# Grouped-query attention inside a four-layer kernel: one engine for the shift, the exp after the transposes, weight projections placed later

## The diff under test

GpSimd subtracts the maximum in all eight rounds. TensorE transposes the shifted scores, and ScalarE's exp reads the bank with the transposed scores and writes the probabilities, one instruction of 128 x 512 a round. The exps before the transposes and the copies after them are gone, on ScalarE and on VectorE. The pieces of layer 2's keys and values stand later in TensorE's program, and their copies out of the banks later in ScalarE's and VectorE's. Piece 13 goes into the last two steps of the first cross-attention. In layer 0 the projection of pair 2 stands ahead of the first transposes. The ring's order of release follows.

```diff
@@ -62,8 +62,9 @@
 WIDTH = {"l1_b": 640}
 
 RELEASED = ["l0_qk0", "l0_qk1", "l0_v0", "l0_qk2", "l0_v1", "l0_qk3", "l0_qk4", "l0_v2", "l0_qk5", "l0_qk6",
-            "l0_v3", "l0_qk7", "l2_k00", "l2_v00", "l2_k01", "l2_v01", "l0_wo", "l2_k02", "l2_v02", "l1_a", "l2_k03",
-            "l2_v03", "l2_k10", "l2_v10", "l2_k11", "l1_b", "l2_v11", "l2_k12", "l2_v12"]
+            "l0_v3", "l0_qk7", "l2_k00", "l2_v00", "l0_wo", "l2_k01", "l2_v01", "l2_k02", "l1_a", "l2_v02", "l2_k03",
+            "l2_v03", "l2_k10", "l1_b", "l2_v10", "l2_k11", "l2_v11", "l2_k12", "l2_q00", "l2_q01", "l2_q02", "l2_o00",
+            "l2_q03", "l2_o01", "l2_v12", "l2_o02", "l2_o03", "l2_k13", "l2_v13"]
 RELEASED += [name for name in CHUNKS if name not in RELEASED]
 SLOT = {}
 for _i, _name in enumerate(CHUNKS):
@@ -423,8 +424,8 @@
         self.scores(e, 0)
         self.project(e, 1)
         self.values(e, 0)
+        self.project(e, 2)
         self.transposes(e, 0)
-        self.project(e, 2)
         self.values(e, 1)
 
     def pe_two_pairs(self, e, s, fill):
@@ -491,8 +492,8 @@
         self.exps(e, 0, 0)
         self.exps(e, 0, 1)
         self.evacuate_qk(e, 1)
+        self.evacuate_qk(e, 2)
         self.act_probs(e, 0)
-        self.evacuate_qk(e, 2)
 
     def act_probs(self, e, n):
         e.wait_ge(self.t_full, 2 * n + 2)
@@ -563,8 +564,8 @@
         self.dve_recip(e, 0, 1)
         self.low_parts(e, 1)
         self.dve_values(e, 0)
+        self.low_parts(e, 2)
         self.dve_probs(e, 0)
-        self.low_parts(e, 2)
         self.dve_values(e, 1)
 
     def dve_two_pairs(self, e, s, fill):
...
@@ -776,19 +776,13 @@
             e.matmul(bank[:, :], g.l1_q[rows, m, :], g.l1_km[rows, m, :], start=True, stop=True)\
                 .then_inc(self.s_full, 1)
 
-    def pt_copied(self, r):
-
-        return (self.pt_dve if r % 2 else self.pt_act), r // 2 + 1
-
     def pe_transposes(self, e, r):
-        g = self.g
-        e.wait_ge(self.exp, r + 1)
-        bank = g.claim(e, f"probsT{r % 2}", self.pt_copied(r))
-        if r == 7:
-            other = g.claim(e, "context", (self.pt_act, 5))
+
+        g = self.g
+        e.wait_ge(self.shifted, r + 1)
+        bank = g.claim(e, f"probsT{r % 2}", (self.pt, r + 1))
         for h in range(4):
-            to = other if r == 7 and h < 2 else bank
-            mm = e.transpose(to[:, h * P:h * P + P], g.sm[:, r % 4, h * P:h * P + P], g.ident)
+            mm = e.transpose(bank[:, h * P:h * P + P], g.sm[:, r % 4, h * P:h * P + P], g.ident)
         mm.then_inc(self.t_full, 1)
 
     def pe_attend(self, e, m):
...
@@ -856,28 +847,12 @@
                          bias=self.scaled_bq[:, m:m + 1], scale=self.SCALE).then_inc(self.q, 1)
 
     def act_exp(self, e, r):
-        g = self.g
-        s = g.sm[:, r % 4, :]
-        if r % 2 == 0:
-            e.wait_ge(self.nmax, r + 1)
-            for h in range(4):
-                at = slice(h * P, h * P + P)
-                a = e.activation(s[:, at], s[:, at], ACT.Exp, bias=self.nm[:, r % 4, h:h + 1], scale=-1.0)
-        else:
-            e.wait_ge(self.shifted, r // 2 + 1)
-            a = e.activation(s, s, ACT.Exp, scale=-1.0)
-        a.then_inc(self.exp, 1)
-
-    def act_probs(self, e, r):
 
         g = self.g
         e.wait_ge(self.t_full, r + 1)
         if r >= 4:
             e.wait_ge(self.c_full, 1)
-        if r == 7:
-            e.activation(g.PT[:, 3, 0:D], g.bank["context"][:, 0:D], ACT.Copy).then_inc(self.pt_act, 1)
-        else:
-            e.activation(g.PT[:, r % 4, :], g.bank[f"probsT{r % 2}"][:, :], ACT.Copy).then_inc(self.pt_act, 1)
+        e.activation(g.PT[:, r % 4, :], g.bank[f"probsT{r % 2}"][:, :], ACT.Exp, scale=-1.0).then_inc(self.pt, 1)
 
     def act_contextT(self, e):
         g = self.g
...
@@ -1011,8 +977,8 @@
 
     @staticmethod
     def bank(n):
-        return {0: "project", 1: "filler", 2: "project", 3: "scores0", 7: "output", 8: "filler", 9: "scores0", 10: "filler", 11: "context"}.get(
-            n, ("filler", "project")[n % 2])
+        return {0: "project", 1: "filler", 2: "project", 3: "scores1", 5: "output", 7: "scores1", 11: "scores0",
+                12: "context"}.get(n, ("filler", "project")[n % 2])
 
     EARLY = 14
     ROUNDED = (15,)
@@ -1228,9 +1194,11 @@
         self.queries(e, 1)
         self.norm.pe_residual(e, self.g.claim(e, "output", self.used))
 
-    def pe_step(self, e, n):
+    def pe_step(self, e, n, fill=None):
         if n < NPAIR:
             self.scores(e, n)
+        if fill:
+            fill()
         if n + 2 < NPAIR:
             self.queries(e, n + 2)
         if n == NPAIR:
@@ -1734,55 +1702,54 @@
             l0.pe_first(e)
             l0.pe_two_pairs(e, 1, lambda: l0.values(e, 2))
             l0.pe_two_pairs(e, 2, lambda: l0.values(e, 3))
-            l0.pe_two_pairs(e, 3, lambda: (l1.pe_keys_values(e), kv.pe(e, 0)))
+            l0.pe_two_pairs(e, 3, lambda: (l1.pe_keys_values(e), kv.pe(e, 0, (0,))))
             l0.scores(e, 7)
             l0.contexts(e, 3)
+            kv.pe(e, 0, (1,))
+            kv.pe(e, 1, (0,))
             l0.outputs(e, 3)
-            kv.pe(e, 1)
             l0.transposes(e, 7)
-            kv.pe(e, 2)
+            kv.pe(e, 1, (1,))
             l0.contexts(e, 4)
-            kv.pe(e, 3, (0,))
+            kv.pe(e, 2, (0,))
             l0.outputs(e, 4)
-            kv.pe(e, 3, (1,))
-            kv.pe(e, 4, (0,))
+            kv.pe(e, 2, (1,))
             l0.pe_sum(e)
-            kv.pe(e, 4, (1,))
-            kv.pe(e, 5)
+            kv.pe(e, 3)
+            kv.pe(e, 4)
             l1.pe_queries(e)
             l0.pe_back(e)
+            kv.pe(e, 5, (0,))
             l1.pe_scores(e, 0)
+            kv.pe(e, 5, (1,))
             kv.pe(e, 6)
-            kv.pe(e, 7, (0,))
             l1.pe_transposes(e, 0)
-            kv.pe(e, 7, (1,))
             l1.pe_transposes(e, 1)
             l1.pe_scores(e, 1)
             l1.pe_transposes(e, 2)
             l1.pe_transposes(e, 3)
-            kv.pe(e, 8)
+            kv.pe(e, 7, (0,))
             l1.pe_attend(e, 0)
             l1.pe_transposes(e, 4)
-            kv.pe(e, 9, (0,))
             l1.pe_transposes(e, 5)
-            kv.pe(e, 9, (1,))
+            kv.pe(e, 7, (1,))
             l1.pe_transposes(e, 6)
             l1.pe_back(e, 0)
             l1.pe_transposes(e, 7)
-            kv.pe(e, 10, (0,))
+            kv.pe(e, 8, (0,))
             l1.pe_context(e, 0)
             l1.pe_attend(e, 1)
-            kv.pe(e, 10, (1,))
+            kv.pe(e, 8, (1,))
             l1.pe_back(e, 1)
-            kv.pe(e, 11, (0,))
+            kv.pe(e, 9, (0,))
             l1.pe_context(e, 1)
             l1.pe_output(e)
-            kv.pe(e, 11, (1,))
+            kv.pe(e, 9, (1,))
+            kv.pe(e, 10)
+            kv.pe(e, 11)
             kv.pe(e, 12)
-            kv.pe(e, 13, (0,))
+            norms[0].pe(e, WARM[0])
             kv.pe_early(e)
-            norms[0].pe(e, WARM[0])
-            kv.pe(e, 13, (1,))
             for i in range(2):
                 if i == 1:
                     kv.pe(e, 14)
@@ -1791,7 +1758,12 @@
                     kv.pe(e, 15, (1,))
                 cross[i].pe_first(e)
                 for n in range(cross[i].STEPS):
-                    cross[i].pe_step(e, n)
+                    if i == 0 and n == NPAIR - 1:
+                        cross[i].pe_step(e, n, lambda: kv.pe(e, 13, (0,)))
+                    elif i == 0 and n == NPAIR:
+                        cross[i].pe_step(e, n, lambda: kv.pe(e, 13, (1,)))
+                    else:
+                        cross[i].pe_step(e, n)
             for m in range(2):
                 last[1].pe_keys(e, m)
             last[1].pe_values(e, (0,))
@@ -1822,33 +1794,24 @@
             kv.act(e, 2)
             kv.act(e, 4)
             l1.act_queries(e)
-            l1.act_exp(e, 0)
-            l1.act_exp(e, 1)
-            l1.act_probs(e, 0)
+            for r in range(4):
+                l1.act_exp(e, r)
             kv.act(e, 6)
-            l1.act_exp(e, 2)
-            l1.act_exp(e, 3)
-            l1.act_probs(e, 2)
-            l1.act_exp(e, 4)
-            l1.act_exp(e, 5)
-            kv.act(e, 8)
-            l1.act_probs(e, 4)
-            l1.act_exp(e, 6)
-            l1.act_exp(e, 7)
-            l1.act_probs(e, 6)
-            l1.act_probs(e, 7)
+            for r in range(4, 8):
+                l1.act_exp(e, r)
             l1.act_context(e, 0)
             l1.act_contextT(e)
+            kv.act(e, 8)
+            l1.act_context(e, 1)
             kv.act(e, 10)
-            l1.act_context(e, 1)
-            kv.act(e, 12)
             for i in range(2):
                 if i == 1:
                     kv.act(e, 14)
                 norms[i].act(e)
+                cross[i].act_first(e)
                 if i == 0:
+                    kv.act(e, 12)
                     kv.act_early(e)
-                cross[i].act_first(e)
                 for n in range(cross[i].STEPS):
```

(47 more changed lines are left out.)

## The computation

```python
# layer 0: attention over 256 positions, 16 heads; then a normalisation
# layer 1: 32 query heads in 8 groups of 4, head size 8, 128 x 128 scores each
scores = jnp.einsum('bkgld,bksd->bkgls', q, k) * scale
scores = scores + encoder_attention_mask[:, :, None, :, :]
attn = jax.nn.softmax(scores, axis=-1)
out = jnp.einsum('bkgls,bksd->bkgld', attn, v)
...
# layer 2: two cross-attentions, 16 heads of 128; keys and values of both need only the context
kh = (kv_in @ wk + bk).reshape(b, t, H, K)
vh = (kv_in @ wv + bv).reshape(b, t, H, K)
# then a GELU MLP; layer 3: two masked attentions and a GELU MLP
```

## The kernel as it stood

| | before |
|---|---|
| time, median of 3 runs (lowest to highest) | 208.55 us (208.35 to 209.81) |
| profiled execution: its own time | 209.04 us |
| its span, slowest core (all cores) | 207.0 us (204.1 to 207.0) |
| busy TensorE products / weight loads | 195.7 us (95%) / 158.6 us (77%) |
| busy VectorE / ScalarE / GpSimd | 103.2 / 104.7 / 57.3 us |
| granted TensorE clock, mean by core | 0.992 to 1.0 |
| DMA share of its 16 engines, 50 to 90 us / 100 to 116 us | 0.95 to 1.01 / 0.15 |

### Its profile

One profiled execution on the slowest core, in us unless ns is written; L12 is line 12 of the kernel. 1 busy time (PEld: TensorE's weight loads), 2 busy tenths in 40 slices (PEclk: granted clock), 3 DMA queues, 4 the chain that ended last, 5 costly groups with the idle time before them and its releaser, 6 DMA issues.

```text
span 207.0 us, 4102 instructions; the slowest of 8 cores (204.1 to 207.0 us)
## 1 busy us (share of the span) xinstructions
PE 195.7 (95%) x1468; PEld 158.6 (77%) x1468; DVE 103.2 (50%) x348; ACT 104.7 (51%) x340; POOL 57.3 (28%) x84
## 2 busy tenths in 40 slices
PE   7799999999989998999999999999999999899894
PEld 7776777879856666677999888998879866666693
DVE  0034858475442569626433345333460479689600
ACT  2152556547342349743585514865628179039350
POOL 3021251907660834912038201221110120110100
PEclk9999999999999999999999999999999999999999
DMA  5999999999999999967800004999940000000000
GB/s 141 253 307 344 330 318 305 293 269 274 338 346 294 211 330 338 321 226 214 237 0 0 0 3 110 274 293 317 336 194 3 0 0 5 0 3 0 3 0 25
DMA packets 10243, 37.55 MB, mean 181 GB/s; under 512 B 1392, under 2 KB 1904, under 8 KB 9584
## 3 DMA queue, kind: packets, MB, share of 16 engines
q1 hardware_dynamic: 9936, 35.20, 55.3%
q0 software_dynamic: 288, 2.10, 2.6%
HBM read 37.16 MB, written 0.13 MB: 180 GB/s over the span
## 4 chain that ended last, share of the span: by engine, by line
PE 77%; DVE 7%; issue 6%; ACT 5%; DMA 3%; POOL 2%; POOLq 0%; DVEq 0%; ACTq 0%
PE output L1222 6%; PE scores L346 5%; PE filler L1047 4%; PE project L1178 4%; PE probsT L383 3%; PE filler L1178 3%; PE output L1366 3%; PE scores L1190 3%; DMA rows_and_weight_ring<-in_first 3%; PE context L356 2%; PE context L399 2%; PE scores L369 2%; PE context L1209 2%; PE probsT L1199 2%; PE project L346 2%
## 5 line engine op out<-in xcount | busy, mean ns | idle before, releaser
L620 POOL TENSOR_TENSOR work<-work,stats 128x512 f32<-128x512 f32 x16 | 16.3, 1040 | 34.9 <-DVE stats L541 34.9
L1222 PE MATMUL output<-rows_and_weight_ring,l_contextT 128*128 128x256 f32 x64 | 16.6, 385 | 0.5 <-DVE l_contextT L1305 0.3
L646 POOL TENSOR_TENSOR stats<-stats,minus_half 128x1 f32<-128x1 f32 x7 | 3.8, 541 | 47.1 <-DVE stats L641 47.1
L1275 ACT ACTIVATE work<-scores,stats 128x129 f32<-128x129 f32 x32 | 11.5, 367 | 10.4 <-DVE stats L1293 10.3
L1323 POOL TENSOR_TENSOR work<-work,stats 128x256 f32<-128x256 f32 x14 | 8.6, 611 | 29.1 <-DVE stats L1297 29.1
L485 ACT ACTIVATE work<-scores,stats 128x256 f32<-128x256 f32 x20 | 9.2, 475 | 8.2 <-DVE stats L536 8.2
L1578 ACT ACTIVATE masked_scores<-masked_scores,stats 128x128 f32<-128x128 f32 x32 | 10.4, 391 | 4.9 <-DVE stats L1635 4.6
L1047 PEld LDWEIGHTS filler<-ctxT,rows_and_weight_ring 128*128 128x128 f32 x92 | 11.1, 191 | 2.2 <-issue 2.1
L1222 PEld LDWEIGHTS output<-rows_and_weight_ring,l_contextT 128*128 128x128 f32 x64 | 11.1, 190 | 2.2 <-issue 0.6
L1047 PE MATMUL filler<-ctxT,rows_and_weight_ring 128*128 128x128 f32 x92 | 11.8, 277 | 0.0
L499 ACT ACTIVATE work<-probsT 128x512 f32<-128x512 f32 x8 | 4.8, 598 | 12.8 <-PE probsT L383 12.7
(11 more groups left out here) (302 smaller groups left out, 516.8 us busy)
## 6 DMA issues: line engine op xcount, KB each, us to landing
rows_and_weight_ring<-in_l_v SPq DMA_DIRECT2D x12, 512.0 KB, 16.4
rows_and_weight_ring<-in_l_qk SPq DMA_DIRECT2D x8, 512.0 KB, 13.1
rows_and_weight_ring<-in_l_k SPq DMA_DIRECT2D x8, 512.0 KB, 22.0
rows_and_weight_ring<-in_l_q SPq DMA_DIRECT2D x8, 512.0 KB, 8.6
rows_and_weight_ring<-in_l_o SPq DMA_DIRECT2D x8, 512.0 KB, 6.4
rows_and_weight_ring<-in_l_m SPq DMA_DIRECT2D x8, 512.0 KB, 12.5
l_value_rows<-in_l_rows SPq DMA_DIRECT2D x2, 1024.0 KB, 20.7
work<-in_l_rows POOLq DMA_DIRECT2D x2, 1024.0 KB, 12.6
```

The source lines that it names most:

```text
L620: e.tensor_tensor(probs, probs, self.rc[:, n % 4, h, :].unsqueeze(2).broadcast_to([P, 2, D]), ALU.mult)\
L1222: mm = e.matmul(g.bank["output"][:, 0:D], self.pair(g.l2_cx[:, n % 2, :])[:, h, :], w[:, 2 * at + h, :], start=False, stop=n == NPAIR - 1 ...
L1275: a = e.activation(g.l2_E[:, n % 3, h, :], g.bank[f"scores{n % 2}"][:, h * (P + 1):(h + 1) * (P + 1)], ACT.Exp, bias=self.nm[:, n % 3, h:h ...
```

## On the chip

New time over old: 1.0155, so slower.

The changed kernel took 210.91 us (median of 5 runs, 210.56 to 211.85), the kernel before 208.35 us (5 runs, 206.92 to 209.81). The ratio is 1.0155, with a 95% interval from 1.0108 to 1.0202: slower by 1 to 2%.

A forecast was written before the change was run, and what follows sets the result against it. The prediction took TensorE to bound the kernel, with only waits to win or add. Its terms, -0.8 -0.8 -0.7 +0.5 +0.6 = -1.2 us, and -0.2 for layer 0's start gave 207.1 us, between 205.2 and 209.2.

The forecast's parts named there:

- I count 0.5 us: Layer 1: GpSimd's eight shifts, with the value rows between fourth and fifth, may hold later transposes back; 0.5 us added.
- The strongest way to be wrong: Layer 1: GpSimd's eight shifts and row work set the pace, half of 4.2 us exposed, 209.8 us; no separate chance given.
- TensorE's work stays the same, only waits can be won or added: TensorE, busy nearly without a break from 50 to 130 us, keeps its total work; only its waits change.
- 0.8 us ahead of layer 0's last output products: Layer 0: TensorE's wait for VectorE's context copy goes, filled by two halves of a piece; 0.8 us won.
- 0.8 us ahead of layer 1's transposes: Layer 1: TensorE's wait for ScalarE's exps ahead of a transpose goes; 0.8 us won.
- The 0.2 us forecast for the start of layer 0: Start of layer 0: a further 0.2 us won, added to the sum of the other terms.
- Piece 13 fills 0.7 us at the end of the first attention: End of the first cross-attention: two halves of piece 13 fill an estimated 0.7 us of free TensorE time.
- piece 12's copy delays its first transposes by 0.6 us: First cross-attention: ScalarE's copy of piece 12 ahead of the first exp delays the first transposes; 0.6 us added.

## Looking back

### Why the prediction was wrong

The forecast was 207.1 us, faster by about 1.4 us in a range from 205.2 to 209.2, and the kernel took 210.91 us, 1.55% slower than the kernel before (1.08 to 2.02%).

**The main cause.** GpSimd works through its program in order, and its fifth shift stood behind a subtraction on value rows that another transfer had yet to bring. On the slowest core the rows landed 16.45 us after the request, GpSimd waited 4.4 us for them, TensorE 2.9 us for GpSimd, and then TensorE ran its next products at half clock. With that one subtraction (the row block below) moved behind the last shift, and nothing else touched, the kernel took 206.92 us, 0.9978 of the kernel before instead of 1.0155. With a subtraction of the same size put in its place (1.04 us against 1.27), but on data that was there, it took 206.50 us. It is the wait, not the work. With layer 1's part of the change alone and all pieces of keys and values where they had been, TensorE waited 2.6 us at the same point on the slowest core, so the later pieces are not needed for it.

**The step that failed** is "I count 0.5 us" for GpSimd holding the later transposes. That step named the shifts, at 1.04 us each, and the value rows between the fourth and the fifth; it gave neither a time at which the rows land nor a working for the 0.5. Measured were 1.2 to 3.2 us of waits on TensorE, by core, and on the two slowest cores about 1.5 us more from the clock. In the kernel before the row block stood behind the shift of round 5, and came up at 82.2 us on the slowest core and at 79.2 on another; three cores even then waited 0.4 to 0.5 us for the transfer, as core 4 here:

```profile
POOL work L1132 <- DMA work<-in_l_rows: 0.5, 1, 0.5
```

So the block had little or no slack there, and the change brought it up at 74.9 us on the slowest core. The transfer's request moved only from 67.0 to 62.0 us there. On the three cores that waited in both kernels, GpSimd came to the block 4.9 to 5.4 us sooner, the request 2.7 to 3.2 us, and the rows landed only 1.7 to 2.5 us sooner. The value rows still shared the DMA engines with the stream of weights. The Trainium skill, "DMA: Bandwidth & Descriptors", section "Queues, rings and completion order", says that each DMA engine takes turns between the queues that have work for it; the trace agrees as far as it goes: it shows both queues moving data from 60 to 80 us, the one with the rows for 26.4% of the engines' time and the one with the weights for 73.5%, and not the turns themselves.

**The strongest way to be wrong was named, with the right ingredient and less than half the price.** It said that GpSimd's row of eight shifts, with its row work waiting for late value rows, could set layer 1's pace, at 209.8 us (by its own terms 209.2: half of 4.2 us on top of 207.1). The pace of eight shifts played no part: with the eight shifts kept and the row block behind them, layer 1 took 18.4 us, against 20.5 before, when three more half pieces of keys and values (2.6 us) stood in it. The price was half of 4.2, 2.1 us, where the slowest core lost 3.2 to the waits and about 1.5 to the clock, which the price lacked. And slower by over 1% had a chance of 0.12, where the transfer's late arrival could have been read from the waits of the other cores.

**"TensorE's work stays the same, only waits can be won or added"** held: 195.7 us busy before, 196.2 after, the half-clock stretch included. Where it held least is the clock, since on two cores the work behind the wait took longer.

**"Removed: 0.8 us ahead of layer 0's last output products, 0.8 us ahead of layer 1's transposes"**: both waits are gone from the trace, and the stage up to layer 1 is 0.5 to 1.0 us shorter beyond the pieces moved. But two new ones stand in layer 1 on every core: 0.9 us of piece 7 for VectorE's maxima, since its bank is now one that round 5's scores had filled, and 0.7 us of piece 5 for the bank that layer 0's row copy still reads. The prediction had neither, though both banks are in the diff. Together, at 1.6 us, they take back what the two removed waits won: with the row block moved, the kernel's ratio to the one before is 0.9978, and its interval includes 1. The 0.2 us forecast for the start of layer 0 came without a row, and no run measured it apart.

**"Piece 13 fills 0.7 us at the end of the first attention, piece 12's copy delays its first transposes by 0.6 us"**: together they forecast -0.1 us; that stage, less the moved pieces, came out at -0.2 to -0.3. The first transposes came 3.3 us after the first scores, against 2.9 before. The delay was 0.4 us instead of 0.6, of which 0.3 is the wait for ScalarE's copy. The terms were about right, and small.

### What to carry to other kernels

Before placing an instruction on an engine's program ahead of critical ones, ask when its last input arrives, and not only how long it takes: a block that waits for a transfer belongs behind everything urgent on that engine. When a stage is pulled forward, list every wait in it for a transfer whose request did not move as far. On several cores look at each core's waits, since waits of 0.4 us on three cores were the sign of a block without slack, and the slowest core sets the time.

### What the runs showed of the hardware

An idle stretch on TensorE can cost more than its length, but its length alone did not decide it. In the changed kernel, waits for the fifth shift of 0.9 to 1.7 us on cores 0, 1 and 4 to 7 left the mean clock at 0.998 to 1.000, and their spans were 205.5 to 206.4 us; waits of 2.6 and 2.9 us on cores 2 and 3 were followed by a stretch at half clock, and their spans were 209.3 and 209.6. In layer 1 core 3 lost 3.4 us against core 1, of which the waits explain 1.9 (3.2 against 1.3) and the slower products about 1.5.

With layer 1's part of the change alone, two cores stood still at nearly the same time and for nearly the same length ahead of the fifth round's transposes: core 4 for 2.6 us, with a clock of 0.62 from 82 to 85 us, and core 0 for 2.7 us, with a clock of 1.00. Layer 1 took 23.7 us on core 4 and 22.3 us on core 0. So 1.4 us is about what the half clock cost by itself here, and why one core fell and the other did not stays open.
